# Row stores on SyncE, a scan swapped by ScalarE throughout, and LoRA rows of two tiles stacked together

## The edit

- The rows of groups 1 to 7 of the convolution kernel go to DRAM from SyncE's queue. Before, ScalarE issued each store at the end of `k_rows`.
- Scan 0 takes its cross products from halves that ScalarE has swapped, at all six steps, as scans 1 and 2 already do. ScalarE makes these swaps between turns, sines and copies. `wrap(6)` and `rotation(6)` move from scan 1 to the end of scan 0.
- The LoRA rows of a pair of tiles are summed, scaled and stacked at once. The high parts are copied by ScalarE.
- `low_w(2)` moves from scan 3 to behind the first masked sum; `low_w(0)` moves behind the masked sum of the second tile.

```diff
-        SWAPPED = (False, True, True, False)
+        SWAP_FROM = (1, 1, 1, ND)
...
+            def store_row(q):
+                u = k_at[q] % 2
+                sp.wait_ge(krow_ready, k_at[q] * 3 + 3)
+                if q - ND_DIR > 1:
+                    sp.wait_ge(toep_ready[q % 2], (q - ND_DIR) // 2 * 16)
+                sp.dma_start(kpad[q % 2, :, Q:2 * Q].rearrange("(s k) j -> k s j", s=2),
+                             krow[u][0:P:32]).then_inc(k_stored[u], 16)
...
             for i in range(4):
                 load_window(i)
+            store_row(1)
+            store_row(2)
             load_toep(1)
             load_toep(2)
...
             load_x(7)
+            store_row(3)
+            store_row(4)
...
             load_w(2)
+            store_row(5)
             load_toep(4)
+            store_row(6)
             load_toep(5)
             load_toep(6)
+            store_row(7)
             load_toep(7)
...
-                if q >= ND_DIR:
-                    act.wait_ge(krow_ready, k_at[q] * 3 + 3)
-                    if q - ND_DIR > 1:
-                        act.wait_ge(toep_ready[q % 2], (q - ND_DIR) // 2 * 16)
-                    act.dma_start(kpad[q % 2, :, Q:2 * Q].rearrange("(s k) j -> k s j", s=2),
-                                  krow[u][0:P:32]).then_inc(k_stored[u], 16)
...
             copy_u(2)
+            swap(0, 1)
             k_rows(1)
             k_rows(2)
-            turns(4)
+            turns(4, range(0, 4))
+            swap(0, 2)
+            turns(4, range(4, G))
             take_y(0, 0)
             copy_v(3)
+            swap(0, 3)
             sines(4)
             turns(5, range(0, 4))
             take_y(0, 1)
             copy_u(3)
             turns(5, range(4, G))
+            swap(0, 4)
             k_rows(3)
             turns(6, range(0, 4))
+            swap(0, 5)
             take_y(0, 2)
             copy_v(4)
+            sines(5)
+            swap(0, 6)
             turns(6, range(4, G))
-            sines(5)
...
+            def round_h(i):
+                act.wait_ge(h_step, i * HS + CG + 1)
+                act.activation(h_stk[0:32, :, :], h_sum[:], ACT.Copy).then_inc(h_hi, 1)
+                act.activation(h_stk[64:96, :, :], h_sum[:], ACT.Copy).then_inc(h_hi, 1)
...
             with act.Fori(0, NT // 2 - 1) as i:
                 t = i * 2
+                round_h(i)
                 for u in range(2):
                     take(t + u, u, i)
...
-                    dve.tensor_tensor(sx[0:N, 0:n, :], s[N:P, :, d - 1, :], cross[N:P], ALU.mult).then_inc(scan_step, 1)
-                    dve.tensor_tensor(sx[N:P, 0:n, :], s[0:N, :, d - 1, :], cross[0:N], ALU.mult).then_inc(scan_step, 1)
+                        dve.wait_ge(swapped, swaps(k, d))
+                        dve.tensor_tensor(sx[:, 0:n, :], sx[:, 0:n, :], cross, ALU.mult).then_inc(scan_step, 1)
...
-            def stack_h(t, u):
+            def stacks(t, i):
+                dve.wait_ge(h_ready, t + 2)
+                own = cst[0:2 * R, C_BM:C_BM + P].unsqueeze(1).to_broadcast([2 * R, 2, P])
                 h = h_sum[:]
+                dve.tensor_copy(h, psY[0:32, :, 0:P]).then_inc(h_step, 1)
                 for k in range(1, CG):
+                    dve.wait_ge(h_step, i * HS + k)
+                    dve.tensor_tensor(h, psY[32 * k:32 * k + 32, :, 0:P], h, ALU.add).then_inc(h_step, 1)
+                dve.wait_ge(h_step, i * HS + CG)
+                dve.tensor_tensor(h, h, own, ALU.mult).then_inc(h_step, 1)
+                stack_b(t + 1, 1, i)
+                dve.wait_ge(h_step, i * HS + CG + 1)
+                dve.wait_ge(h_hi, i * 2 + 2)
+                dve.tensor_tensor(h_stk[32:64, :, :], h, h_stk[0:32, :, :].bitcast(F32),
                                   ALU.subtract).then_inc(h_step, 1)
...
-                if (d, after) == (4, 0):
-                    low_w(2)
+                pass
...
             x1_early(slice(0, EARLY), 1, 2 + (NG - 1) * YQ)
+            low_w(2)
             low_w(3)
-            low_w(0)
             x1_early(slice(EARLY, LATE), 2, NG * YQ)
             x1_last()
             low_x(0, 0)
             make_x1(1, 1, 0)
+            low_w(0)
             low_x(1, 1)
```

More of the change, by code:

```diff
@@ L137, in conv_then_lora @@
         b_stk = [sb(f"b_stk{u}", [KB, L], F32R) for u in range(2)]
-        h_stk = [sb(f"h_stk{u}", [KB, P], F32R) for u in range(2)]
+        h_stk = sb("h_stk", [KB, 2, P], F32R)
         bias_in, bias_hi = scratch[ones_rows, 0, :], scratch[ones_rows, 1, :]
@@ L170, in conv_then_lora @@
         a_f = [sb("a_f0", [P, ND, 2 * R], stack=two), None]
-        h_sum = sb("h_sum", [2 * R, P], stack=two)
-        h_f32 = sb("h_f32", [2 * R, P], stack=two)
+        h_sum = sb("h_sum", [2 * R, 2, P], stack=two)
         xt[1] = sb("xt1", [P, ND, 2, H], stack=two)
@@ L253, in conv_then_lora @@
         h_step = sem("h_step")
+        h_hi = sem("h_hi")
         out_ready = sem("out_ready")
@@ L262, in conv_then_lora, with step_ops, scan_at @@
         PB = (4, 1, 0, 2, 3, 4, 1, 0)
-        SWAPPED = (False, True, True, False)
-        STEP_OPS = tuple(4 if s else 5 for s in SWAPPED)
-        def scan_base(k):
-            return sum(STEP_OPS[:k]) * (ND - 2)
+        SWAP_FROM = (1, 1, 1, ND)
+        SCAN = range(1, ND - 1)
+        def step_ops(k, d):
+            return 4 if d >= SWAP_FROM[k] else 5
+        def scan_at(k, d):
+            return sum(step_ops(j, e) for j in range(k + 1) for e in SCAN if (j, e) < (k, d))
         def scan_done(g):
-            return scan_base(UNIT_OF[g] + 1)
+            return scan_at(UNIT_OF[g], ND)
         def swaps(k, d):
-            return 2 * ((ND - 2) * sum(SWAPPED[:k]) + d)
+            return 2 * sum(e >= SWAP_FROM[j] for j in range(k + 1) for e in SCAN if (j, e) <= (k, d))
         GEN = (1, 0, 2, 3, 4, 5, 6, 7)
@@ L294, in conv_then_lora @@
         CG = 4
-        HS = CG + 4
+        HS = CG + 2
         EARLY = H - G
@@ L588, in _ @@
             pe.wait_ge(bias_ready, 2)
-            pe.wait_ge(ones_made, 2)
+            pe.wait_ge(ones_made, 1)
             def lora_h(u):
@@ L620, in by_w_hi, with by_w_lo @@
                         lora_h(1)
-            def by_w_lo(t, u):
+            def by_w_lo(t, u, i):
                 for half, cols in enumerate(halves):
@@ L628, in by_w_lo @@
                     if half == 0:
-                        pe.wait_ge(h_step, t * HS + HS)
+                        pe.wait_ge(h_step, i * HS + HS)
                         pe.wait_ge(b_ready, t + 1)
-                    pe.matmul(acc(u, cols), h_stk[u][:, :], b_stk[u][:, cols],
+                    pe.matmul(acc(u, cols), h_stk[:, u, :], b_stk[u][:, cols],
                               start=False, stop=True).then_inc(out_ready, 1)
@@ L638, in _ @@
                 for u in range(2):
-                    by_w_lo(i * 2 + u, u)
+                    by_w_lo(i * 2 + u, u, i)
         @block.scalar
@@ L684, in swap @@
                     act.wait_ge(u_copied, (groups[-1] - ND_DIR) * 2 + 2)
-                act.wait_ge(scan_step, scan_base(k) + 4 * (d - 1))
+                act.wait_ge(scan_step, scan_at(k, d))
                 act.activation(sx[0:N, 0:n, :], s[N:P], ACT.Copy).then_inc(swapped, 1)
@@ L905, in _ @@
                     copy_b(u, i + 1)
+            round_h(NT // 2 - 1)
             take(NT - 2, 0, NT // 2 - 1)
@@ L977, in scan @@
                 groups = UNITS[k]
-                base, n = scan_base(k), G * len(groups)
+                n = G * len(groups)
                 s = st[:, SLOT[groups[0]] * G:SLOT[groups[0]] * G + n, :, :]
@@ L983, in scan @@
                 dve.wait_ge(u_copied, (groups[-1] - ND_DIR) * 2 + 2)
-                for d in range(1, ND - 1):
-                    done = base + 5 * (d - 1)
+                for d in SCAN:
+                    done = scan_at(k, d)
+                    swap_made = d >= SWAP_FROM[k]
                     if done:
@@ L988, in scan @@
                     dve.tensor_tensor(sa[:, 0:n, :], s[:, :, d - 1, :], own, ALU.mult).then_inc(scan_step, 1)
-                    dve.tensor_tensor(sx[0:N, 0:n, :], s[N:P, :, d - 1, :], cross[N:P], ALU.mult).then_inc(scan_step, 1)
-                    dve.tensor_tensor(sx[N:P, 0:n, :], s[0:N, :, d - 1, :], cross[0:N], ALU.mult).then_inc(scan_step, 1)
+                    if not swap_made:
+                        dve.tensor_tensor(sx[0:N, 0:n, :], s[N:P, :, d - 1, :], cross[N:P], ALU.mult).then_inc(scan_step, 1)
+                        dve.tensor_tensor(sx[N:P, 0:n, :], s[0:N, :, d - 1, :], cross[0:N], ALU.mult).then_inc(scan_step, 1)
                     dve.wait_ge(scan_step, done + 1)
@@ L994, in scan @@
                     beside(d, 0)
[L995 to L1018, removed]
+                    if swap_made:
+                        dve.wait_ge(swapped, swaps(k, d))
+                        dve.tensor_tensor(sx[:, 0:n, :], sx[:, 0:n, :], cross, ALU.mult).then_inc(scan_step, 1)
```

(34 more changed lines are left out.)

## What the kernel has to compute

```python
# x: (32, 64, 1024), B, H, L
K = 2 * einsum('hn,hnl->hl', Ct, exp(P)).real        # S4D kernel: 64 modes per head
y = irfft(rfft(x, 2L) * rfft(K, 2L))[..., :L] + x * D[:, None]
x = x + y * mask                                     # mask: position < length of the batch row
base = einsum('bti,oi->bto', x, W) + b               # 1024 x 1024
h = einsum('bti,bir->btr', x, A[slot])               # rank 16, one adapter per batch row
x = x + base + 2.0 * einsum('btr,bro->bto', h, Bm[slot])
```

## Baseline

| | |
|---|---|
| timed runs | 338.7, 337.3, 337.46 us |
| profiled execution, time | 339.59 us |
| its span | 337.8 us |
| TensorE busy | 316.8 us, 94% |
| VectorE busy | 248.9 us, 74% |
| ScalarE busy | 178.1 us, 53% |
| granted TensorE clock, mean | 0.995 |
| 137 to 150 us: granted clock | 0.88 |
| 40 to 60 us: VectorE, ScalarE busy | 19.5, 15.5 us |
| 60 to 80 us: VectorE, ScalarE busy | 17.2, 15.8 us |
| 150 to 337 us: TensorE, VectorE, ScalarE busy | 184.7, 115.6, 64.0 us |

### Its profile

How to read it: one execution, slowest core, us unless ns; L and a number is a source line. 1 busy time by engine, 2 the same in 40 slices (tenths; PEclk the granted TensorE clock), 3 DMA queues, 4 the chain that set the end, 5 groups by cost and what they waited for, 6 DMA issues and landing times.

```text
span 337.8 us, 5429 instructions
## 1 busy us (share of the span) xinstructions
PE 316.8 (94%) x1806; PEld 263.9 (78%) x1806; DVE 248.9 (74%) x428; ACT 178.1 (53%) x298; POOL 4.6 (1%) x18
## 2 busy tenths in 40 slices
PE   0597999999999998899999999999999999999996
PEld 0496999988898887678778788788788788788784
DVE  6998699898899999799796395495595494594510
ACT  5989777689787884702803604505406307208202
POOL 0400000000000000000000000000000000000000
PEclk9999999999999999799999999999999999999999
DMA  7900899007802261032342152241241331422003
GB/s 225 419 32 5 251 333 406 10 0 262 356 8 64 62 196 56 0 126 62 125 162 87 62 171 78 68 171 71 98 150 62 136 113 71 159 81 106 18 0 124
DMA packets 23383, 42.11 MB, mean 125 GB/s; under 512 B 2616, under 2 KB 14280, under 8 KB 21962
## 3 DMA queue, kind: packets, MB, share of 16 engines
q1 hardware_dynamic: 23138, 41.66, 34.9%
q10 hardware_dynamic: 232, 0.29, 0.2%
HBM read 33.48 MB, written 8.46 MB: 124 GB/s over the span
## 4 chain that ended last, share of the span: by engine, by line
PE 73%; DVE 13%; ACT 8%; issue 3%; DMA 1%; ACTq 0%; DVEq 0%
PE psU L610 18%; PE psU L615 18%; PE psU L627 18%; PE psY L497 4%; PE psV L540 3%; PE psU L454 3%; PE psY L594 2%; PE psU L631 2%; PE psV L440 2%; ACT turn L649 2%; ACT sx L687 1%; ACT x L722 1%; ACT sx L686 1%; DVE w_lo L967 1%; DMA prm<-par 1%
## 5 line engine op out<-in xcount | busy, mean ns | idle before, releaser
L871 ACT ACTIVATE res<-psU 128x512 f32<-128x512 f32 x32 | 18.4, 598 | 126.2 <-PE psU L631 126.1
L610 PE MATMUL psU<-w_hi,xs_hi 128*128 128x512 f32 x256 | 64.0, 403 | 2.4 <-ACT xs_hi L890 2.4
L627 PE MATMUL psU<-w_lo,xs_hi 128*128 128x512 f32 x256 | 64.9, 395 | 0.0
L615 PE MATMUL psU<-w_hi,xs_lo 128*128 128x512 f32 x256 | 64.5, 398 | 0.0
L610 PEld LDWEIGHTS psU<-w_hi,xs_hi 128*128 128x128 f32 x256 | 49.1, 192 | 14.8 <-issue 2.8
L615 PEld LDWEIGHTS psU<-w_hi,xs_lo 128*128 128x128 f32 x256 | 47.5, 188 | 12.5 <-issue 1.6
L627 PEld LDWEIGHTS psU<-w_lo,xs_hi 128*128 128x128 f32 x256 | 48.2, 188 | 11.6
L1250 DVE TENSOR_TENSOR xs_lo<-xt,xs_hi 128x1024 fp32r<-128x1024 f32 x16 | 19.6, 1225 | 23.0 <-ACT xs_hi L852 22.5
L1240 DVE TENSOR_TENSOR zt<-x,mask 128x1024 f32 (+1 forms) x15 | 30.0, 1999 | 1.4 <-DVE xt L1243 1.2
L527 PE MATMUL psY<-x,toep 128*128 128x256 f32 x96 | 29.5, 389 | 1.5 <-ACT x L722 1.5
L649 ACT ACTIVATE turn<-cst,tmp 128x128 int32<-128x128 f32 x64 | 25.9, 481 | 1.5 <-ACT krow L701 1.2
(11 more groups left out here) (150 smaller groups left out, 423.4 us busy)
## 6 DMA issues: line engine op xcount, KB each, us to landing
x<-xT SPq DMA_DIRECT2D x8, 1024.0 KB, 9.4
xt<-xB SPq DMA_DIRECT2D x16, 512.0 KB, 4.2
out<-res SPq DMA_DIRECT2D x32, 256.0 KB, 2.0
window<-kdir SPq DMA_DIRECT2D x8, 512.0 KB, 7.0
toep<-kpad SPq DMA_DIRECT2D x7, 512.0 KB, 3.8
w_raw<-wT SPq DMA_DIRECT2D x1, 2048.0 KB, 7.6
w_raw<-wT SPq DMA_DIRECT2D x2, 1024.0 KB, 10.7
a_raw<-loraA SPq DMA_DIRECT2D x32, 64.0 KB, 1.8
```

Source lines behind the costliest of these rows:

```text
L610: pe.matmul(acc(u, cols), xs_hi[u][:, c, :], w_hi[:, c, cols], start=(c == 0), stop=False)
L615: pe.matmul(acc(u, cols), xs_lo[u][:, c, :], w_hi[:, c, cols], start=False, stop=False)
L627: pe.matmul(acc(u, cols), xs_hi[u][:, c, :], w_lo[:, c, cols], start=False, stop=False)
```

## Forecast, written ahead of the run

The prediction took TensorE to bound the kernel, with time to gain only in the 136 us before the tiles. Its terms, 0.4 + 1.2 + 0.9 = 2.5 us, gave 334.9 us, range 332.7 to 337.3.

## Measured

The edit hardly moved the run time (-0.44%).

The changed kernel took 336.96 us (median of 12 runs, 336.09 to 337.41) and the kernel before 339.16 us (12 runs, 337.3 to 339.91). The ratio is 0.9956, 95% interval 0.9936 to 0.9975: 1.5 us faster, with 0.8 to 2.2 us inside the interval. The quotient of the two medians would be 0.9935, 2.2 us, the far edge of that interval.

The account below looks back on a forecast made before the run.

Parts of the forecast that it names:

- the swapped scan: First scan, before the tiles: VectorE loses 4.1 us of work, waits for turns and swaps give most back, 0.4 us remains.
- the row stores: Before the last group: ScalarE's 0.6 us idle per store goes, output copies hold TensorE up less, about 1.2 us gained.
- the handover: Last scan's end to first tile matmul: the low part leaving the scan closes some 0.9 us of TensorE's 2.35 us gap.
- the likeliest case: Whole kernel: faster by over 0.5%, chance 0.60.
- The way to the other side: First scan: swaps push ScalarE's copies for TensorE back 2 to 3 us, time 339.5 us; chance of slower 0.09.
- The clock dip behind the handover: First pair of tiles, 137 to 150 us: granted clock 0.88 costs about 1.8 us, left as it is.
- Stacking: From the first tile matmul on: shared stacking of LoRA rows takes VectorE work nobody waits for, so no time gained.

## Looking back

### Why the forecast was right in direction and too large

The forecast was 334.9 us, 2.5 us faster, from three terms: 0.4 us for the swapped scan, 1.2 us for the row stores, 0.9 us at the handover. Measured were 1.5 us (ratio 0.9956, interval 0.9936 to 0.9975), and 1.88 us in the traces from TensorE's second make_v (its second block of 16 matmuls `psV<-rot,pows`, near 30 us) to the first matmul of the second stage (the first tile matmul). The median of 336.96 us lies in the forecast range; the likeliest case, faster by over 0.5%, did not come by the ratio.

Step by step, the stores brought TensorE 1.73 us at the last group of the first stage (1.2 forecast), the scan part took 0.42 us of it (0.4 of gain forecast), and the handover to the second stage brought 0.57 us (0.9 forecast): 1.88 us, where the forecast had 2.5. The largest miss is the scan.

**The main cause of the gain is the stores and the late low parts, and the scan part takes some of it back.** Every number of this paragraph is that stretch, 105.75 us in the kernel before. With the row stores alone moved to SyncE it took 104.49 us, with the low parts alone late 104.85 us, with both and the joint stacking but the scan as before 103.43 us, with the whole change 103.87 us.

**Row stores, forecast 1.2 us: 1.26 us alone, in part by luck.** The reasoning was that each store leaves ScalarE idle about 0.6 us, that the copies behind it, which free PSUM, hold TensorE up, and that TensorE so reaches the last group 1.2 us sooner. The mechanism is right: with the stores gone from ScalarE, the copy behind the row follows at once, and TensorE's 0.84 us gap at 88 us is 0.26 us. But at the last group it was worth 1.73 us: 0.47 us near 71 us, 0.58 near 88, 0.27 from 109 to 113, 0.45 near 120. TensorE then waited 0.49 us for the last scan, and 1.26 us were left at the first tile matmul. The forecast's own list, 0.21 and 0.84 us and about 0.4 us at three more places, adds up to 2.25 us, of which it expected 1.2 without saying why; in the profile before TensorE waited for such a copy at two more places only, 0.25 and 0.18 us, and the first of them stayed, at 0.30 us. The Trainium skill, "DMA: Bandwidth & Descriptors", section "Issuing engines are not separate DMA queues", says that all issuing engines share the same 16 DMA engines and that a second issuer saves only the sequencer's issue time. The traces agree: what came back was ScalarE's issue gap, while loads of the Toeplitz tiles took a median of 3.8 us to land before and 4.0 us with the stores moved.

**Handover, forecast 0.9 us: 0.90 us alone, 0.57 us in company.** The chain from the last scan's end through VectorE's masked sum to ScalarE's split of the first tile sets it, as the forecast said. Without the 1.22 us of `low_w(2)` (VectorE's making of one of the eight low parts of W) in the last scan, the gap before the first tile matmul fell from 2.35 to 1.65 us. But the forecast added this to TensorE's earlier arrival at the last group, and that arrival is not on this chain. In all seven kernels the first tile matmul came 6.64 to 6.67 us behind the masked sum. In the changed kernel TensorE arrived 1.31 us sooner (1.6 were forecast), the masked sum started 1.88 us sooner, and so 0.57 us came at the handover; the gap was still 2.10 us.

**Swapped scan, forecast 0.4 us of gain: the step that failed, a loss of 0.44 us.** The forecast walked the two queues to the end of scan 0, found VectorE waiting for turns and swaps, and said that 0.4 us remains. The waits were there: VectorE was idle 2.79 us for the turns of step 2 and 1.57 us for the swap of step 4, and did 26.1 us of work from 36 to 68 us where it had done 28.1. The scan even ended 1.1 us sooner, counted from the second make_v, and TensorE stopped waiting for it, which brought it 0.35 us by 68 us, near the 0.4 us of the forecast. What the walk left out stood right behind its end: `rotation(6)` and `wrap(6)`, two operations of VectorE that prepare group 6, now run before scan 1, 1.73 us in which nobody needs their results. Scan 1 began 0.44 us later than before, ScalarE stood idle 1.09 us for its first step, and ScalarE's queue of turns, sines and swaps then delayed the copy of an output for which TensorE waited 1.08 us at 81 us, in place of 0.25. With only these two operations put back beside scan 1, that gap was 0.30 us, the stretch 103.21 us and the time 335.93 us (ratio 0.992, interval 0.9892 to 0.9948). So the place of two operations that nobody waits for costs 0.66 us. What the swaps are worth without that cost, 0.22 us between two single profiles (103.43 without the scan part, 103.21 with it), is little more than the 0.14 us by which blocks of equal programs differ, and is not shown.

**The way to the other side.** The forecast named one: the swaps push ScalarE's copies for TensorE back, 339.5 us. With the swaps alone, the stores still on ScalarE, this happened and was worse, 341.12 us (ratio 1.0085, interval 1.0057 to 1.0114): TensorE gained a gap of 0.73 us at 57 us, and its gap of 0.25 us near 82 us grew to 1.34 us. In the full change the stores' removal made the room: the first of these gaps is not there. The terms were added as if independent, which holds at the first tile matmul for stores and low parts (1.26 + 0.90 alone, 2.32 us together, with the stacking) and not for the swaps: 2.30 us of loss on their own, 0.44 us in company.

**The clock dip behind the handover, priced at about 1.8 us and left as it is.** It came in some runs of either kernel and not in others, and cost 1.4 to 1.5 us where it came (last section).

**Stacking, forecast nothing: right.** It took most of the 19.0 us off VectorE, but from the first tile matmul to the end the two profiles take 201.33 and 201.37 us. In profiles without the clock dip this part takes 199.80 us with the low parts alone late and each tile's rows stacked by themselves, and 199.89 and 199.93 us with the joint stacking. TensorE never waited in this stage, before or after. The stacking was not run alone.

### What to carry to other kernels

When work moves off an engine, walk the queues past the point where the saving ends: what is put in the room that came free stands ahead of the next stage, and an operation with slack belongs behind the one that another engine waits for. Before adding an engine's earlier arrival to what a later step gains, ask which chain the next stage hangs on: time that TensorE gained behind the input of the last scan was given back at the handover. On an engine whose queue frees buffers for the bottleneck, an issue gap of 0.6 us counts like work, and has to go before the engine is given more. Where the start and the clock vary between runs, compare kernels by stretches between the same two instructions of an engine whose program is unchanged.

### What the runs showed of the hardware

**A clock dip at the handover that comes in some runs only, about 1.5 us.** Windows of the changed kernel, then of the kernel with the low parts alone late (window, length, busy time of PE, PEld, DVE, ACT and POOL, granted clock, DMA share, GB/s):

```profile
134.00:137.00 3.00, 3.00 (x10) 2.33 (x10) 2.90 (x3) 2.56 (x4) 0.00 (x0) 0.64 0.00 0
137.00:140.00 3.00, 3.00 (x12) 2.40 (x11) 2.94 (x3) 1.86 (x3) 0.00 (x0) 0.79 0.00 0
```

```profile
134.00:137.00 3.00, 2.10 (x9) 1.74 (x10) 2.58 (x4) 2.65 (x6) 0.00 (x0) 1.00 0.00 0
137.00:140.00 3.00, 3.00 (x15) 2.41 (x14) 2.90 (x3) 1.40 (x2) 0.00 (x0) 1.00 0.00 0
```

The mean granted clock of 0.64 and 0.79 in the first is time at the lower of two levels, 1.2 GHz, mixed with time at 2.4 GHz. The first 16 tile matmuls took 5.55 us there and 4.00 us in the second. From the first tile matmul to the end, the four profiles with the dip took 201.29 to 201.37 us, the three without 199.80 to 199.93 us. The kernel before showed a mean clock of 1.000 in nine of 21 runs (spans 335.4 to 335.8 us) and 0.995 in twelve (336.9 to 338.2 us), the changed kernel 0.995 in six of 12, the row stores alone in seven of 12, the change without its scan part in two of 11, the swaps alone in all six, the late low parts alone in none of ten (four showed 0.999), the change with the two operations put back in none of six. So the ratios hold a share of the dip beside the stretch. Within one group the start still varies: the changed kernel's median span is 1.0 us under that of the kernel before at 1.000 (334.6 against 335.6 us) and 2.4 us at 0.995 (335.25 against 337.65 us), and the row stores alone gain 0.2 us at 1.000 (335.4 us). Whole times can't settle parts of this size, and the stretches are of one profile each. A shorter gap does not explain it: TensorE was idle 2.10 us ahead of the tiles in a profile with the dip, and 2.11 us in one without. What decides is open.

**A start that varies by over 1 us.** The 36 warm-up matmuls took 10.62 us in the profile before, 9.82 us in the one after and 9.40 to 10.92 us in the others, with the same code. Windows of the kernel before, then of the kernel after, in the warm-up:

```profile
14.00:16.00 2.00, 2.00 (x6) 1.55 (x6) 2.00 (x9) 1.99 (x3) 0.00 (x0) 1.00 1.03 434
16.00:18.00 2.00, 2.00 (x8) 1.65 (x7) 2.00 (x11) 2.00 (x6) 0.00 (x0) 1.00 0.73 299
18.00:20.00 2.00, 2.00 (x11) 1.74 (x10) 1.93 (x9) 2.00 (x7) 0.00 (x0) 1.00 0.04 16
```

```profile
14.00:16.00 2.00, 2.00 (x8) 1.64 (x7) 2.00 (x8) 1.99 (x3) 0.00 (x0) 1.00 1.06 446
16.00:18.00 2.00, 2.00 (x11) 1.77 (x10) 2.00 (x13) 2.00 (x6) 0.00 (x0) 1.00 0.41 164
```

The matmuls go from 6 to 11 in 2 us, one window sooner in the kernel after, while the column of the granted clock says 1.00 throughout. The warm-up began 0.20 us sooner in the kernel after and was 0.80 us shorter, and of this 0.86 us is left at the second make_v, before the change could act. The Trainium skill, "TensorE: Matmul & The Clock Gate", section "What's actually happening", says that the number of matmuls at the cold pace differs between runs of one kernel. The warm-up times agree with that.
